# One expert-to-partition pattern for all routed tiles, and routing weights spread once per chunk

**Profile.** The page is one execution under the profiler, slowest core; times in us unless marked ns, Lnnn a source line. Parts: engine busy times, 40 slices in busy tenths (PEclk is TensorE's granted clock), DMA queues, the critical chain, the costliest instruction groups (busy, mean ns, idle before and its releaser), DMA issues.

```text
span 706.8 us, 12674 instructions
## 1 busy us (share of the span) xinstructions
PE 626.1 (89%) x3282; PEld 501.6 (71%) x3282; DVE 553.6 (78%) x1359; ACT 451.8 (64%) x1101; POOL 361.1 (51%) x478
## 2 busy tenths in 40 slices
PE   2643637999999998899999999999999799999997
PEld 2432535566666666799999999999998566666664
DVE  5979898765757979799999989999887876575653
ACT  2353602646464443799999999999997364646443
POOL 0455261464646545766555656566552146464643
PEclk9965555999999999999999999999999799999999
DMA  8000000000000000000000000000000000000001
GB/s 259 7 0 0 1 0 30 2 0 1 0 0 1 0 1 0 1 0 1 0 0 0 0 0 0 0 0 0 0 1 1 0 1 0 1 16 0 15 1 30
DMA packets 6818, 6.60 MB, mean 9 GB/s; under 512 B 1260, under 2 KB 5612, under 8 KB 6788
## 3 DMA queue, kind: packets, MB, share of 16 engines
q1 hardware_dynamic: 6788, 6.26, 3.0%
HBM read 5.21 MB, written 1.05 MB: 9 GB/s over the span
## 4 chain that ended last, share of the span: by engine, by line
PE 77%; DVE 16%; issue 3%; POOL 1%; ACT 1%; DMA 1%; POOLq 0%; SPq 0%; DVEq 0%; ACTq 0%
PE PS L191 17%; PE PS L1353 15%; PE PS L193 14%; PE PS L192 14%; PE PS L1373 8%; PE PS L1233 4%; DVE DIAG L503 1%; PE PS L1188 1%; DVE stats L455 1%; DVE FW L485 1%; DMA X<-x 1%; PE PS L1128 1%; DVE WDH L552 1%; DVE FW L597 1%; DVE F L614 1%
## 5 line engine op out<-in xcount | busy, mean ns | idle before, releaser
L379 POOL TENSOR_TENSOR HL<-F,HH 128x512 fp32r<-128x512 f32 x104 | 134.1, 1290 | 118.7 <-ACT HH L1009 118.7
L1353 PE MATMUL PS<-F,FW 128*128 (+1 forms) x512 | 131.3, 380 | 0.1
L433 POOL TENSOR_TENSOR F<-F,rz 128x256 f32<-128x256 f32 x128 | 78.7, 615 | 102.2 <-DVE rz L876 101.6
L1086 ACT ACTIVATE F<-PS,nmax 128x256 f32<-128x256 f32 x256 | 120.5, 484 | 3.0 <-DVE nmax L885 3.0
L1023 ACT ACTIVATE F<-PS 128x512 f32<-128x512 f32 x104 | 62.2, 598 | 88.6 <-PE PS L193 81.3
L776 DVE TENSOR_TENSOR F<-F,PS 128x512 f32<-128x512 f32 x88 | 60.4, 687 | 66.9 <-PE PS L1233 51.0
L880 DVE TENSOR_TENSOR HL<-PS,HH 128x512 fp32r<-128x512 f32 x128 | 88.5, 691 | 22.7 <-ACT HH L1081 21.2
L191 PE MATMUL PS<-HH,VH 128*128 128x256 f32 x256 | 96.1, 375 | 0.2 <-DVE HL L880 0.2
L1353 PEld LDWEIGHTS PS<-F,FW 128*128 128x128 f32 x512 | 87.6, 190 | 7.1 <-issue 0.3
L781 DVE TENSOR_TENSOR F<-F,PS 128x512 f32<-128x512 f32 x104 | 71.5, 687 | 20.5 <-PE PS L193 14.1
L885 DVE TENSOR_REDUCE nmax<-PS 128x2 f32<-128x512 f32 x128 | 87.1, 681 | 0.1
(11 more groups left out here) (204 smaller groups left out, 1301.7 us busy)
## 6 DMA issues: line engine op xcount, KB each, us to landing
out<-X SPq DMA_DIRECT2D x4, 256.0 KB, 2.3
FW<-w_gate SPq DMA_DIRECT2D x1, 832.0 KB
FW<-w_up SPq DMA_DIRECT2D x1, 832.0 KB
FW<-w_down SPq DMA_DIRECT2D x1, 832.0 KB
FW<-rope SPq DMA_DIRECT2D x1, 512.0 KB, 3.3
WQ<-w_qkv SPq DMA_DIRECT2D x1, 320.0 KB, 6.5
WS<-w_ssm SPq DMA_DIRECT2D x1, 256.0 KB, 6.0
F<-select SPq DMA_DIRECT2D x1, 132.0 KB
```

Source lines behind the costliest of these rows:

```text
L379: nc.gpsimd.tensor_tensor(HL[slot(k, 4)][:, :], HF[slot(k, 3)][:, :], HH[slot(k, 4)][:, :].bitcast(F32), ALU.subtract).then_inc(G["lo"], 1)
L433: nc.gpsimd.tensor_tensor(PN[k][:, T:2 * T], PN[k][:, T:2 * T], rz[k][:, 1:2].broadcast_to([P, T]), ALU.mult).then_inc(SH["pn"], 1)
L1086: last = nc.scalar.activation(PN[k][:, i * T:(i + 1) * T], score_bank(k)[:, i * T:(i + 1) * T], ACT.Exp, bias=nmax[k][:, i:i + 1], accum_o ...
L1353: last = nc.tensor.matmul(score_bank(k)[:, i * T:(i + 1) * T], QP[k][:, i * P:(i + 1) * P], KF[:, bass.ts(x // HEADS, T)], start=True, sto ...
```

**Timings so far.**

| what | value |
| --- | --- |
| median of the runs | 708.49 us |
| span of the profiled execution | 706.8 us |
| PE busy | 626.1 us (89%), 3282 matmuls |
| DVE busy | 553.6 us (78%) |
| ACT busy | 451.8 us (64%) |
| POOL busy | 361.1 us (51%) |
| chain that ended last, by engine | PE 77%, DVE 16%, issue 3% |
| of that chain, the spreading matmul (PE PS L1233) | 4% |
| DVE product with the spread weights (L776), 88 times | 60.4 us busy, 687 ns each; 66.9 us idle before |

**Computes.**

```python
H, E, K, I = 128, 8, 2, 176
scores = softmax(xf @ w_router.T)                # 2048 tokens x 8 experts
topk_w, topk_idx = top_k(scores, K)
topk_w = topk_w / topk_w.sum()
cw = (one_hot(topk_idx, E) * topk_w[..., None]).sum(axis=1)
g = einsum('th,ehi->tei', xf, wg)
u = einsum('th,ehi->tei', xf, wu)
eo = einsum('tei,eih->teh', silu(g) * u, wd)
y = einsum('te,teh->th', cw, eo)                 # every expert is computed, cw weighs it
y = y + silu(xf @ wg_s) * (xf @ wu_s) @ wd_s     # the shared expert
```

**Patch.** On the host the middle rows are reordered: each expert's 176 rows are cut into 11 pieces of 16, and every routed tile takes one piece of each of the eight experts, so that in all 11 tiles partitions 16e to 16e+15 belong to expert e. Columns of the gate and up weights and rows of the down weights are reordered alike. The table SEL shrinks from 11 x 128 to 128 columns. One matmul per chunk spreads the weights into bank 4, where all 11 tiles read them; in the first chunk it stands where the first one stood, in the others ahead of gate 0. It waits for the copy of the turned weights and for the SiLU of the chunk before, whose last gate product lies in the same bank.

```diff
+        SPREAD = bank[4][:, :]
...
                         if k < ROUTED:
-                            dve.wait_ge(G["cw"], c * ROUTED + (k + 1))
+                            if k == 0:
+                                dve.wait_ge(G["cw"], c + 1)
                             link(nc.vector.tensor_tensor(SG[slot(k, 2)][:, :], SG[slot(k, 2)][:, :],
-                                                         bank[4 + k % 2][:, :], ALU.mult))
+                                                         SPREAD, ALU.mult))
...
-                def spread_weights(c, k):
-
-                    if k < ROUTED:
-                        if k == 0:
-                            pe.wait_ge(R["cwT"], c + 1)
-                        nc.tensor.matmul(bank[4 + k % 2][:, :], SEL[:, k * P:(k + 1) * P], CWT[:, bass.ts(c, CHUNK)],
-                                         start=True, stop=True).then_inc(G["cw"], 1)
+                def spread_weights(c, first):
+
+                    pe.wait_ge(R["cwT"], c + 1)
+                    if not first:
+                        pe.wait_ge(G["silu"], c * KT)
+                    nc.tensor.matmul(SPREAD, SEL[:, :], CWT[:, bass.ts(c, CHUNK)],
+                                     start=True, stop=True).then_inc(G["cw"], 1)
...
                     for k in range(KT):
+                        if k == 0 and not first:
+                            spread_weights(c, False)
                         if not (first and k in (2, 3)):
                             gate(c, k, first)
                         up(c, k, first)
...
                             gate(c, 3, first)
-                            spread_weights(0, 0)
-                        if not (k == 0 and first):
-                            spread_weights(c, k)
+                            spread_weights(0, True)
...
-        w = np.concatenate([np.transpose(routed, (1, 0, 2)).reshape(P, E * FF), shared], axis=1)
+        by_tile = np.transpose(routed.reshape(E, P, ROUTED, P // E), (1, 2, 0, 3)).reshape(P, E * FF)
+        w = np.concatenate([by_tile, shared], axis=1)
...
-    down = np.concatenate([L0_ffn_wd.reshape(E * FF, P), L0_ffn_wd_s], axis=0)
-    select = np.zeros((3, E, ROUTED * P), np.float32)
+    routed_down = np.transpose(L0_ffn_wd.reshape(E, ROUTED, P // E, P), (1, 0, 2, 3)).reshape(E * FF, P)
+    down = np.concatenate([routed_down, L0_ffn_wd_s], axis=0)
+    select = np.zeros((3, E, P), np.float32)
     for e in range(E):
-        select[:, e, e * FF:(e + 1) * FF] = 1
+        select[:, e, e * (P // E):(e + 1) * (P // E)] = 1
```

More of the change, by code:

```diff
@@ L109, in build @@
         WDH, WDL = sb("WDH", [P, KT * P], F32R), sb("WDL", [P, KT * P], F32R)
-        SEL = sb("SEL", [3 * E, ROUTED * P], BF16)
+        SEL = sb("SEL", [3 * E, P], BF16)
         EXN = sb("EXN", [P, E])
@@ L147, in build @@
         V = F[2][:, :].rearrange("p (t n) -> p t n", n=P)
-        SELF = F[5][0:3 * E, 0:ROUTED * P]
+        SELF = F[5][0:3 * E, 0:P]
         VH, VL = ([sb(f"{name}{n}", [P, TB * P], F32R) for n in range(2)] for name in ("VH", "VL"))
@@ L1453, in laid_out @@
         ident=np.eye(P, dtype=np.float32),
-        select=select.reshape(3 * E, ROUTED * P),
+        select=select.reshape(3 * E, P),
         expert_no=np.tile(np.arange(E, dtype=np.float32), (P, 1)),
```

**Forecast.** The prediction took TensorE's queue in the feed-forward stages as the bound: 41.6 us saved, less 6 at chunk boundaries and 4 for late products, about 32 us. It forecast 677 us, with 668 to 688 holding it 8 times in 10.

**After the run.** Faster: a run takes 2.8% less time than it did.

The changed kernel takes 688.68 us (median of 4 runs, 687.43 to 691.71) where the kernel before takes 708.5 us in the same session: a ratio of 0.9724, 95% interval 0.9702 to 0.9747. It gains 19.8 us, not the 31.5 us forecast, and its time lies 0.7 us above the range.

A forecast was written before the change was run, and what follows sets the result against it.

The forecast's parts named there:

- What bounds the kernel: In the two feed-forward stages TensorE, busy for the whole 58 us stretch shown, was said to set the pace.
- The price of a spread, 0.52 us, and 41.6 us for 80 of them: On TensorE, each spreading matmul with its slower steps costs about 0.52 us; dropping ten per chunk saves 41.6 us.
- The chunk boundary, 6 us: From the second chunk on, TensorE awaits ScalarE's copy of the turned weights, about 1 us in each of six chunks.
- the two handovers: Around ScalarE's copy at the chunk boundary, estimated at 0.3 to 0.4 us on top of the 0.59 us copy.
- The allowance of 4 us for late products: In the feed-forward stages, 4 us for late VectorE products, its routing coming in bursts at near 74% busy.

**Why the prediction was wrong.**

The change takes ten of eleven spreading matmuls out of each chunk, and less of their time comes back as gain than forecast: 19.8 us and not 31.5. The main cause is a chain over two engines that did not get shorter when TensorE did. Behind tile 5 ScalarE loads a function table for the next chunk's exponential and another for the SiLU after it, 2.84 us in all with the exponential, and VectorE idles 2.55 us. Then VectorE runs the softmax and the search for the best two experts of the next chunk in order between its products (SiLU times up) for tiles 6, 7 and 8; the search alone is 2.76 us. At the new pace TensorE waits for tile 8's product, because its up matmuls for tile 10 write the bank which that product reads: in six chunks they start about 1.8 us late, and those of tiles 8 and 9 slightly. Taking out either link removes most of the wait. With the search left out the changed kernel takes 676.74 us and not 688.68, 11.9 us less; with the search kept and the table loads gone (a SiLU in place of the exponential) it takes 678.3 us, 10.4 us less. In the kernel before, leaving out the search gained nothing (708.76 us without it against 708.92, ratio 0.9998, 0.9985 to 1.0011).

- **What bounds the kernel: right, for the kernel before.** TensorE's queue was said to set the pace, and in the stretch of 58 us that was looked at it was busy for all of it. After the change it is busy for 54.42 of 58 us, and in the rest it waits for VectorE and ScalarE.
- **The price of a spread, 0.52 us, and 41.6 us for 80 of them: the price right, the sum short of 5 us.** With the search left out and the one spread moved back, so that both waits are gone, a middle chunk shrinks from 35.06 to 29.83 us, which is 0.52 us for each of its ten spreads. The whole kernel then takes 672.09 us: 36.4 us under 708.5. The 5.2 us that lack lie outside the middle chunks, as the traces have it. From the turning of the weights in a stage's first chunk to the next turning, and from the first stage's last turning to its last down product, ten spreads went too, and the time shrank by 3.8, 3.7 and 2.8 us where 5.2 each was forecast. TensorE has new waits there: its up of tile 3 waits 0.36 us for VectorE just where a spread stood, and its first turning for the attention 1.21 us for VectorE's norm. These were read and not tried, and the prediction's sum had no term for them.
- **The chunk boundary, 6 us: right in kind, somewhat too large.** TensorE was said to stand still for 1 us in each of six boundaries, as the spread now follows the turning of the weights and needs ScalarE's copy. It stands still for 0.75 to 0.94 us, with a copy of 0.57 us in the one shown. The 0.3 to 0.4 us set for the two handovers came from no row; in that boundary they are 0.04 us from the turning's end to the copy and 0.25 us from the copy's end to the spread. Putting the spread back behind up of tile 0 gave 684.28 us, 4.4 us less.
- **The allowance of 4 us for late products: the step that failed.** VectorE's routing was known to come in bursts, but was priced by a share: 35.49 us of work in 58 us, near 74% when the stretch shrinks. The share was no guide. In the changed kernel VectorE has 36.26 us of work in 58 us and TensorE waits for it; with both waits gone it has 38.43 us in 58 us and TensorE never stands still there. What counts is one stretch: from the first table load to the end of tile 8's product ScalarE and VectorE take 11.3 us before and 11.2 us after, while TensorE lost four spreads between its gate of tile 6 and its up of tile 10, 2.08 us. The trace of before had the number: tile 8's product ended 0.36 us before the matmul that waits for its bank. 2.08 less 0.36 is an estimate of 1.7 us of waiting, made from rows of before alone; measured are 1.8 us, and about 2 us for each of the six chunks with the small waits at tiles 8 and 9. This term was sized at 4 us and measured 11.9.

So 41.6 - 5.2 (starts and ends) - 11.9 (search ahead of tile 8's product) - 4.4 (boundary) = 20.1 us, against 19.8 us measured. This sum is no further proof: the 5.2 us are what is left of 41.6 with both waits gone, so that it tests only whether the two edits add up, and medians of four runs do not resolve tenths of a microsecond.

Inside the search 1.1 us is waiting: its two mask comparisons take 1.38 us in the tiles' loops and 0.29 us at the start of a stage, and in the loops they end with the low part that GpSimd is making. That wait was no new one, as it stood in the kernel before with the same 1.38 us. It was not stepped around by changing operands: with the masks' operand in PSUM the kernel took 687.36 us, and with the sum reduced from one operand as well 688.08 us, for the wait went to the next instruction each time.

**What to carry to other kernels.**

When the engine that sets the pace gets faster, look through one period of the trace for the place where another engine finishes with the least to spare, and subtract from it the gain over the stretch that leads there: here 0.36 us of slack stood against 2.08 us, while the busy shares looked harmless. Count the stretch from where the other engines' chain starts. Work that comes in a burst in one place of an in-order queue is priced by that place and by how late the queue gets there, so a delay on a third engine (here the table loads, without which the kernel took 678.3 us and not 688.68) belongs to the sum. A result that is made just ahead of its first use wants something between the two, and moving its use to the front of a loop takes that away, which cost 4.4 us here.

**What the runs showed of the hardware.**

Some of VectorE's tiny operations stand still beside a GpSimd instruction, and for as long as that one still runs. Two comparisons of 128x32 with both operands in SBUF take 0.29 us alone and 1.38 us beside a 1.3 us GpSimd subtraction; a sum of 128x4, likewise from SBUF, takes 0.15 us and 1.05 us; an addition of a constant to 128x4 takes 0.17 us and 0.87 us. That GpSimd is the cause is read from the ends, which fall together; the same kernel with GpSimd idle there was not run. The comparisons with one operand in PSUM (0.28 us for the pair) and a reduction of one operand (0.15 us) ran beside it without delay.

The Trainium skill, page "SBUF — State Buffer", section "Who interferes with whom", states that a VectorE instruction with two SBUF inputs contends with a GpSimd instruction that reads SBUF, that one with at most one SBUF input outside the two-port modes does not, and that the later one blocks fully. The trace agrees on the comparisons and the sum, at the numbers above. The same section counts the operation of a tensor with a scalar among those that can enter a two-port mode and then contend, and the 0.87 us of the added constant agree; whether it ran in such a mode the trace does not say.

A function table on ScalarE takes 1.28 us to load, and an exponential between two SiLUs pays it twice; the operation itself took 0.23 us. From the start of the load to that of the exponential it is 567.13 - 565.84 = 1.29 us. The Trainium skill, page "ScalarE: Activation LUTs", section "What ACT_TABLE_LOAD costs", gives the same load time and adds a drain that brings a switch to 2.66 us. The trace agrees on the load and shows no such drain here, so a switch is 1.29 us in this kernel.
